# A decoder layer on one core: the 20 products without a reader left out, and the orders of all five engines anew

## The chip, the cores and the metric

One core of a Trainium2 chip runs the whole program. The metric is the device time of one execution, in microseconds (us). The kernel before took 357.85 us, the median of three runs (357.31 to 359.12).

## The reference

A layer of a decoder works on `x`, 16 sequences of 128 tokens with 128 channels, all in f32. It has three parts, each with a layer normalisation ahead of it and its result added to `x`:

```
# 1. time mixing (RWKV): three projections of x and of x one token earlier, then a scan over the tokens
key, value, receptance = k_in @ wk.T, v_in @ wv.T, sigmoid(r_in @ wr.T)
out[t] = (e1*num + e2*v) / (e1*den + e2)      # num, den and a running maximum are carried from token to token
x = x + (receptance * out) @ wo.T
# 2. cross attention: 16 heads of 8 channels, 77 context rows of 96 channels for each sequence
x = x + softmax(q @ k.T * scale, masked) @ v @ Wo
# 3. eight experts, all computed; entmax gates
gates = entmax_bisect(x @ Wr + br);  h = relu(x @ W1[e] + b1[e]);  y = h @ W2[e] + b2[e]
x = x + sum over e of gates[:, e] * y
```

## The kernel before

The work is cut in two ways. The time mixing goes by eight chunks of two sequences (`CHUNKS`), numbered 0 to 7. The attention goes by single sequences, and the experts by five groups of 2, 2, 4, 4 and 4 sequences (`SIZES`), numbered 0 to 4. A name like `scores 0 7` below is the step `scores` of group 0, part 7. Each sequence has four parts of scores.

Each engine works off a list of steps written out by hand. The table `PLACES` gives each kind of step of each engine the places of its parts in that engine's list, and `program(engine)` sorts them. So the numbers of the table are the order, and nothing else is. Engines wait for each other through semaphores, and each engine issues strictly in its order: a step that must wait holds up everything behind it on its engine.

The steps that matter here:

- TensorE: `turn` (transposes by the identity, L1254: `turn 0` and `turn 1` of the chunks of the time mixing, `turn 2` of the sequences for the experts), `key`, `value`, `receptance` (L1265 and L1266, a product with the current and one with the previous token), `scores` (L1328), `turn_probs` (L1337), `probs_v` (L1354 and L1358), `turn_heads` (L1371), `attended` (L1377), `hidden` (L1405 to L1407, an f32 product in three parts `w_lo`·`x_hi`, `w_hi`·`x_lo`, `w_hi`·`x_hi`), `down` (L1433 to L1435, likewise) and `gated` (L1447, transposes of the experts' result).
- TensorE also has the step `warm` (L1364). It multiplies the identity by the first 256 columns of the packed constants into `bank_y`. Nobody reads the result, it waits for nothing, and nobody waits for it. `bank_y` is first read after `down 0` has written it.
- VectorE (DVE): the statistics (`stats`, L939, L942) and normalisations (`norm`, L960), the scans and the arithmetic of the time mixing (L984 to L1070), the maxima of the scores and their subtraction (`peak` L1122, `scores` L1131), the attention's division (`weigh`, L1141, L1145), its addition to the residual (`attended`, L1152), `x_lo` (`turn 2`, L973, on which the first `hidden` of a group waits), the gates, and the addition of the gated experts (`gated`, L1221).
- ScalarE (ACT): moves from PSUM, exponentials, `hid_hi` and `hid` (L846, L850). GpSimd (POOL): the low parts of weights and hidden values (`w_lo` L624, `hid_lo` L638) and the reciprocal roots of the normalisations (`rstd`, L649). SyncE issues all DMAs.

The step `warm` in the code, and the loop that runs each list:

```
def warm():
    mm(bank_y[:, 0:2 * P], ident, pk[:, 0:2 * P], start=True, stop=True)
...
for st in orders["tensor"]:
    if st[0] in run:
        run[st[0]](st)
```

Of the kernel before, what the change touches and what calls it, by code (L numbers as in the profile page):

```python
# [113 lines left out]
def group_of(i):  # L114
# [7 lines left out]
        "load": (0, 3, 6, 9, 13, 14, 16, 17, 18, 22, 23, 31, 33, 34, 35, 38),  # L122
        "replicate": (1, 2, 4, 11, 15, 20, 21, 27, 28, 49, 52, 56, 57, 67, 68, 73),
        "keys": (5, 8, 12, 24, 30, 36, 37, 45, 47, 53, 54, 61, 65, 71, 74, 78),
        "stack": (7, 10, 19, 29, 32, 39, 42, 46, 48, 55, 58, 64, 66, 72, 75, 79),
        "query": (None, 25, 40, 43, 50, 59, 69, 76),
        "ask": (None, 26, 41, 44, 51, 60, 70, 77),
        "store": (62, 63, 80, 81, 82),
    },
    "gpsimd": {  # L130
        "stats0": (0, 1, 2, 3, 7, 8, 17, 18),
        "exponent": (None, 4, None, None, None, 10, None, None, None, 14, None, None, None, 22, None, None, None, 30,
            None, None, None, 98, None, None, None, 125, None, None, None, 134, None, None),
        "denominator": (5, 13, 21, 29, 73, 110, 128, 148),
        "split": (6, 9, 12, 15, 16, 19, 20, 24, 25, 26, 37, 44, 46, 51, 61, 72),
        "stats1": (11, 23, 47, 71, 93, 124, 144, 156),
        "stats2": (27, 28, 54, 55, 79, 88, 104, 107, 122, 139, 149, 153, 178, 187, 191, 195),
        "hidden": (31, 32, 33, 34, 35, 36, 38, 39, 40, 42, 43, 45, 48, 49, 50, 52, 53, 56, 57, 58, 59, 60, 62, 63,
# [9 lines left out]
    "scalar": {
        "turn0": (0, 8, 11, 25, 31, 41, 82, 339),
        "key": (1, 14, 21, 36, 68, 232, 293, 346),  # L150
        "value": (2, 10, 15, 38, 78, 265, 314, 358),
        "exp": (3, 4, 5, 6, 18, 20, 26, 27, 30, 37, 39, 40, 61, 62, 72, 73, 79, 80, 124, 161, 255, 264, 266, 273,
            327, 328, 330, 331, 354, 355, 373, 395),
        "receptance": (7, 22, 23, 35, 70, 270, 301, 353),
        "keys": (9, 16, 17, 55, 75, 113, 122, 208, 226, 278, 281, 329, 362, 408, 416, 462),
        "split": (12, 13, 19, 29, 32, 42, 44, 52, 54, 65, 69, 107, 112, 123, 141, 153),
        "turn1": (24, 63, 131, 193, 245, 334, 388, 429),
        "query": (28, 66, 136, 198, 249, 340, 392, 432),
        "scores": (33, 34, 46, 47, 50, 51, 57, 58, 91, 93, 97, 98, 108, 109, 114, 116, 166, 167, 174, 175, 179, 180,
            185, 187, 227, 228, 233, 234, 243, 247, 250, 252, 283, 286, 292, 296, 306, 307, 320, 321, 359, 368, 369,  # L160
            370, 376, 378, 389, 393, 417, 420, 437, 442, 443, 444, 465, 466, 471, 472, 481, 490, 496, 497, 506, 507),
        "turn_probs": (43, 45, 48, 49, 53, 56, 59, 60, 95, 96, 104, 105, 111, 115, 117, 118, 172, 173, 177, 178, 182,
            184, 195, 197, 230, 235, 242, 244, 248, 251, 254, 256, 285, 295, 297, 298, 311, 312, 324, 326, 361, 372,
            374, 379, 381, 382, 391, 401, 428, 440, 441, 449, 453, 454, 468, 470, 478, 480, 485, 498, 504, 505, 509,
            511),
        "turn_heads": (64, 67, 120, 132, 186, 209, 257, 267, 309, 344, 394, 405, 463, 493, 512, 522),
        "turn2": (71, 74, 144, 146, 205, 225, 271, 282, 332, 377, 404, 410, 484, 515, 521, 523),
        "hidden": (76, 77, 81, 83, 84, 85, 90, 92, 94, 103, 106, 110, 119, 121, 125, 130, 133, 134, 135, 142, 143,
# [1337 lines left out]
```

## Time and profile before

| what | value |
|---|---|
| median of three runs | 357.85 us |
| the profiled execution, its own time | 357.42 us |
| its span, first to last instruction | 355.6 us |
| TensorE busy | 330.1 us, 93% of the span |
| VectorE busy | 263.6 us, 74% |
| ScalarE busy | 285.7 us, 80% |
| GpSimd busy | 251.1 us, 71% |
| mean granted TensorE clock | 0.992 |

The time of the execution is 1.8 us above its span, which is what lies around the first and the last instruction. A busy share is a mean over the whole span. The start, the middle and the end of this program have different limits, so they must be read stretch by stretch. In the granted clock 1.00 is TensorE's full level of 2.4 GHz and 0.50 its lower one of 1.2 GHz.

### The profile page before, as it was taken

How to read it: one execution, taken by the hardware profiler on the slowest of the kernel's cores; microseconds unless marked ns; L12 is line 12 of the kernel's file. 1: busy time of each engine (PE TensorE's matmuls, PEld its weight loads, DVE VectorE, ACT ScalarE, POOL GpSimd, SP SyncE). 2: the span in 40 equal slices, each digit the busy share in tenths (PEclk: the TensorE clock that was granted, in tenths of full speed). 3: DMA queues.
4: the chain of work that ended last, by engine and by line, in shares of the span. 5: the costliest groups of instructions: out<-in, count | busy, mean ns of one | idle time of the engine just before them, and what ended most of it. 6: DMA issues, size and time to landing. Idle time of an engine off the chain costs nothing.

```text
span 355.6 us, 7197 instructions
## 1 busy us (share of the span) xinstructions
PE 330.1 (93%) x2058; PEld 287.8 (81%) x2058; DVE 263.6 (74%) x767; ACT 285.7 (80%) x653; POOL 251.1 (71%) x296
## 2 busy tenths in 40 slices
PE   3686898998989999999999999999999998999995
PEld 2464787898879999998888888888888886888884
DVE  6999999889898887889897867887445425857213
ACT  3345576988989998888988888879888984999993
POOL 2677675976986674666889657867576664899883
PEclk9899999999999999999999999999999999999998
DMA  6547284532511324233015033133011000000000
GB/s 193 119 139 165 72 181 123 132 84 77 146 7 49 99 69 107 53 84 64 3 46 136 21 64 89 23 78 100 30 48 47 0 2 0 1 31 1 3 0 30
DMA packets 32647, 24.16 MB, mean 68 GB/s; under 512 B 23136, under 2 KB 27584, under 8 KB 32608
## 3 DMA queue, kind: packets, MB, share of 16 engines
q1 hardware_dynamic: 32608, 23.70, 26.4%
q8 instruction: 17, 0.28, 0.3%
q14 instruction: 22, 0.18, 0.2%
HBM read 17.67 MB, written 6.01 MB: 67 GB/s over the span
## 4 chain that ended last, share of the span: by engine, by line
PE 69%; POOL 10%; DVE 9%; issue 7%; ACT 4%; DMA 1%; DVEq 0%; POOLq 0%; ACTq 0%
PE bank_z L1405 7%; PE bank_z L1406 7%; PE bank_y L1433 7%; PE bank_z L1407 7%; PE bank_y L1435 7%; PE bank_y L1434 7%; PE bank_o L1354 5%; POOL hid_lo L638 4%; PE bank_m L1337 4%; PE bank_m L1447 3%; PE bank_s L1328 2%; POOL rstd L649 2%; PE bank_o L1358 2%; POOL w_lo L624 2%; PE bank_m L1305 1%
## 5 line engine op out<-in xcount | busy, mean ns | idle before, releaser
L638 POOL TENSOR_TENSOR hid_lo<-hid,hid_hi 128x512 fp32r<-128x512 f32 (+1 forms) x160 | 171.7, 1085 | 54.4 <-ACT hid L850 51.2
L846 ACT ACTIVATE hid_hi<-bank_z,pk 128x512 fp32r<-128x512 f32 (+1 forms) x160 | 96.8, 605 | 13.6 <-PE bank_z L1407 7.0
L850 ACT ACTIVATE hid<-bank_z,pk 128x512 f32<-128x512 f32 (+1 forms) x160 | 96.8, 605 | 0.9 <-POOL hid_lo L638 0.7
L1405 PE MATMUL bank_z<-x_hi,w_lo 128*128 128x512 f32 (+1 forms) x160 | 62.3, 389 | 1.8 <-DVE x_lo L973 1.1
L1433 PE MATMUL bank_y<-hid_hi,w_lo 128*128 128x512 f32 (+1 forms) x156 | 60.1, 385 | 0.3 <-POOL hid_lo L638 0.2
L1221 DVE SCALAR_TENSOR_TENSOR resid<-bank_m,gates,resid 128x128 f32<-128x128 f32 x126 | 36.2, 344 | 27.0 <-PE bank_m L1447 26.5
L1406 PE MATMUL bank_z<-x_lo,w_hi 128*128 128x512 f32 (+1 forms) x160 | 56.1, 351 | 0.0
L1407 PE MATMUL bank_z<-x_hi,w_hi 128*128 128x512 f32 (+1 forms) x160 | 55.9, 349 | 0.0
L1435 PE MATMUL bank_y<-hid_lo,w_hi 128*128 128x512 f32 (+1 forms) x156 | 54.2, 347 | 0.0
L1434 PE MATMUL bank_y<-hid_hi,w_hi 128*128 128x512 f32 (+1 forms) x156 | 54.0, 346 | 0.0
L1122 DVE TENSOR_REDUCE smax<-bank_s 128x4 f32<-128x308 f32 x64 | 29.7, 471 | 17.3 <-PE bank_s L1328 17.2
L1354 PEld LDWEIGHTS bank_o<-vbd,probT 128*128 128x128 f32 x256 | 34.0, 192 | 1.4 <-ACT probT L828 0.2
L1405 PEld LDWEIGHTS bank_z<-x_hi,w_lo 128*128 128x128 f32 x160 | 30.3, 189 | 5.9 <-issue 2.3
L828 ACT ACTIVATE probT<-bank_m 128x256 f32<-128x256 f32 x64 | 27.3, 440 | 8.4 <-PE bank_m L1337 8.0
L1407 PEld LDWEIGHTS bank_z<-x_hi,w_hi 128*128 128x128 f32 x160 | 30.1, 188 | 4.3
L1354 PE MATMUL bank_o<-vbd,probT 128*128 128x18 f32 x256 | 32.7, 248 | 0.0
L1435 PEld LDWEIGHTS bank_y<-hid_lo,w_hi 128*128 128x128 f32 x156 | 29.3, 188 | 4.0
L1433 PEld LDWEIGHTS bank_y<-hid_hi,w_lo 128*128 128x128 f32 x156 | 29.5, 189 | 3.7 <-issue 0.5
L1406 PEld LDWEIGHTS bank_z<-x_lo,w_hi 128*128 128x128 f32 x160 | 30.4, 190 | 2.5
L1434 PEld LDWEIGHTS bank_y<-hid_hi,w_hi 128*128 128x128 f32 x156 | 29.6, 190 | 2.1
L819 ACT ACTIVATE prob<-gaps 128x512 f32<-128x512 f32 x64 | 27.6, 465 | 4.5 <-DVE gaps L1131 4.2
L1131 DVE TENSOR_TENSOR gaps<-bank_s,smax 128x308 f32<-128x308 f32 x64 | 29.7, 474 | 1.2
(147 smaller groups left out, 670.1 us busy)
## 6 DMA issues: line engine op xcount, KB each, us to landing
k_stack<-k_spill SPq DMA_DIRECT2D x16, 308.0 KB, 3.8
w_raw<-w SPq DMA_DIRECT2D x16, 256.0 KB, 3.0
q_stack<-q_spill SPq DMA_DIRECT2D x7, 384.0 KB, 3.5
k_stack<-k_spill SPq DMA_DIRECT2D x16, 154.0 KB, 3.9
q_spill<-q_parts SPq DMA_DIRECT2D x7, 256.0 KB, 2.2
k_spill<-k_parts SPq DMA_DIRECT2D x64, 19.2 KB, 1.7
resid<-x SPq DMA_DIRECT2D x8, 128.0 KB, 3.1
k_spill<-hid SPq DMA_DIRECT2D x3, 308.0 KB, 2.6
```

Of the source, the lines that this page charges most:

```text
L638: nc.gpsimd.tensor_tensor(hid_lo[:, i % HIDS, 0:n], hid[:, i % HS, 0:n], hid_hi[:, i % HIDS, 0:n].bitcast(F32), ALU.subtract).then_inc(hid ...
L846: nc.scalar.activation(hid_hi[:, i % HIDS, 0:n], z, ACT.Relu, bias=bias)
L850: nc.scalar.activation(hid[:, i % HS, 0:n], z, ACT.Relu, bias=bias).then_inc(hid_ready, 1)
L1122: done(st, v.tensor_reduce(smax[:, u % 2, :], s, AX_X, ALU.max))
L1221: ins = v.scalar_tensor_tensor(r, src[:, b * C:(b + 1) * C], gates[:, g % 2, b, e:e + 1], r, ALU.mult, ALU.add)
L1354: ins = mm(outputs()[:, at], probT[:, n % 3, k * P:(k + 1) * P], vbd[:, i % 3, at], start=(q == 0 and k == 0), stop=False)
L1405: mm(z, w1_lo[:, at], hi, start=True, stop=False)
L1406: mm(z, w1_hi[:, at], lo, start=False, stop=False)
L1407: mm(z, w1_hi[:, at], hi, start=False, stop=True).then_inc(z_full, 1)
L1433: mm(y, w2_lo[:, at], hi, start=(s % FT == 0), stop=False)
L1434: mm(y, w2_hi[:, at], hi, start=False, stop=False)
L1435: ins = mm(y, w2_hi[:, at], lo, start=False, stop=(s % FT == FT - 1))
```

## The change

`WARM` goes from 20 to 0, so the 20 products of L1364 are no longer issued. All 83, 229, 592, 677 and 464 other steps of SyncE, GpSimd, ScalarE, TensorE and VectorE are still there, each once. Their numbers in `PLACES` are new: on TensorE 469 of the 677 now stand at another place, on VectorE 324 of 464, on ScalarE 338 of 592, on GpSimd 76 of 229 and on SyncE 61 of 83. The mean move is about two places and the longest is 28 (on ScalarE). Nothing else of the code changes. One line of the table is gone, so every line number behind it is lower by one in the changed kernel.

```diff
-WARM = 20
+WARM = 0
...
     "tensor": {
-        "turn0": (0, 6, 10, 20, 24, 35, 85, 389),
-        "warm": (1, 2, 9, 17, 26, 27, 29, 30, 31, 36, 37, 38, 42, 51, 59, 60, 61, 72, 78, 87),
...
+        "turn0": (0, 4, 7, 16, 19, 25, 68, 363),
...
     "vector": {
...
-        "weigh": (83, 96, 142, 152, 196, 211, 245, 250, 284, 316, 359, 369, 408, 425, 438, 444),
+        "weigh": (83, 94, 145, 151, 194, 208, 247, 250, 284, 315, 358, 369, 410, 429, 436, 444),
```

The first place is TensorE's list from the end of the second sequence's attention up to the transposes for the experts of group 0. `probT` and `prob` are probabilities, `heads` the attention's result. Before:

```order
L1364 MATMUL bank_y<-pk 128x256 x3
L1337 MATMUL bank_m<-pk,prob 128x128 x5
L1354 MATMUL bank_o<-vbd,probT 128x18 x2
L1358 MATMUL bank_o<-vbd,probT 128x72
L1254 MATMUL bank_m<-pk,xn_mix 128x128 x2
L1354 MATMUL bank_o<-vbd,probT 128x18 x2
L1371 MATMUL bank_m<-pk,heads 128x128
```

Now, with every line number lower by one:

```order
L1336 MATMUL bank_m<-pk,prob 128x128 x5
L1253 MATMUL bank_m<-pk,xn_mix 128x128 x2
L1370 MATMUL bank_m<-pk,heads 128x128
L1353 MATMUL bank_o<-vbd,probT 128x18 x4
L1357 MATMUL bank_o<-vbd,probT 128x72
```

The three products without a reader ahead of the last five transposes of probabilities are gone, and the transpose of the chunk (`xn_mix`) and that of the first heads stand ahead of the last `probs_v`.

The second place is VectorE's list from the second division of the attention (`rsum`, `heads`) to the second `x_lo`, the last thing that the first `hidden` waits for. Before:

```order
L1045 TENSOR_TENSOR ta<-ta,tb 128x256
L1053 SCALAR_TENSOR_TENSOR tb<-er,tc 128x256
L1141 RECIPROCAL rsum<-bank_o 128x16
L1145 TENSOR_TENSOR heads<-bank_o,rsum 128x128
L1152 TENSOR_TENSOR resid<-resid,bank_m 128x128
L1096 TENSOR_TENSOR q_parts<-bank_m,q_parts 128x256
```

Now:

```order
L1140 RECIPROCAL rsum<-bank_o 128x16
L1144 TENSOR_TENSOR heads<-bank_o,rsum 128x128
L1151 TENSOR_TENSOR resid<-resid,bank_m 128x128
L938 BN_STATS bn<-resid 128x6
L941 BN_AGGR mv<-bn 128x2
L1095 TENSOR_TENSOR q_parts<-bank_m,q_parts 128x256
L1044 TENSOR_TENSOR ta<-ta,tb 128x256
L1052 SCALAR_TENSOR_TENSOR tb<-er,tc 128x256
L959 TENSOR_SCALAR xn_mix<-resid,mv,rstd 128x128
```

Two operations of the time mixing (`ta`, `tb` of chunk 2) moved from ahead of the attention's division to behind it, and a normalisation of chunk 6 (`xn_mix`), which stood behind `x_lo`, now stands ahead of it.

The third place is TensorE's list where the experts of the last group begin. `xn_attend` is the last sequence's transpose and `bank_z` the first `hidden` of group 4. Before:

```order
L1433 MATMUL bank_y<-hid_hi,w_lo 128x512
L1434 MATMUL bank_y<-hid_hi,w_hi 128x512
L1435 MATMUL bank_y<-hid_lo,w_hi 128x512
L1254 MATMUL bank_m<-pk,xn_attend 128x128
L1405 MATMUL bank_z<-x_hi,w_lo 128x512
```

Now:

```order
L1253 MATMUL bank_m<-pk,xn_attend 128x128
L1432 MATMUL bank_y<-hid_hi,w_lo 128x512
L1433 MATMUL bank_y<-hid_hi,w_hi 128x512
L1434 MATMUL bank_y<-hid_lo,w_hi 128x512
L1404 MATMUL bank_z<-x_hi,w_lo 128x512
```

The last `down` of group 3 moved from ahead of that transpose to behind it. On VectorE the four additions of one `gated` of group 3 (L1221) moved at the same place from behind the last `x_lo` to ahead of the last `xn_attend`.

## Rows read from the trace of the kernel before

**Rows 1.** The page: busy time by engine; granted clock in 40 slices, in tenths.

```profile
PE 330.1 (93%) x2058; PEld 287.8 (81%) x2058; DVE 263.6 (74%) x767; ACT 285.7 (80%) x653; POOL 251.1 (71%) x296
PEclk9899999999999999999999999999999999999998
```

**Rows 2.** Busy time by stretch: stretch, its length, busy PE, PEld, DVE, ACT, POOL, PEclk, DMA share.

```profile
5.20:15.90 10.70, 6.81 (x28) 5.44 (x29) 10.04 (x50) 4.00 (x11) 4.43 (x8) 0.99 0.69 181
15.90:19.10 3.20, 2.85 (x9) 1.86 (x8) 2.99 (x9) 0.49 (x2) 1.72 (x2) 0.50 0.04 11
19.10:39.70 20.60, 14.88 (x73) 11.31 (x73) 20.09 (x50) 10.23 (x27) 16.23 (x20) 1.00 0.61 153
39.70:60.50 20.80, 19.28 (x128) 16.49 (x128) 19.82 (x60) 14.25 (x41) 12.16 (x16) 1.00 0.49 118
60.50:104.00 43.50, 40.13 (x309) 36.98 (x308) 39.43 (x122) 38.79 (x107) 36.44 (x48) 1.00 0.39 99
120.00:296.00 176.00, 175.84 (x1116) 155.85 (x1114) 127.01 (x364) 155.12 (x348) 122.59 (x131) 1.00 0.23 56
```

**Rows 3.** Line L1364 alone, by stretch: length, busy PE and PEld with their instructions.

```profile
5.20:39.70 34.50, 6.06 (x18) 4.13 (x18) 0.95 0.58 149
39.70:60.50 20.80, 5.39 (x20) 3.45 (x20) 1.00 0.49 118
60.50:104.00 43.50, 0.59 (x2) 0.31 (x2) 1.00 0.39 99
```

**Rows 4.** TensorE in order of time, first 61 us: start, us, operation, idle before.

```profile
6.42 1.92 PE L1364 MATMUL bank_y<-pk 128*128 128x256 f32 x4
8.12 0.97 PE L1265 MATMUL bank_m<-xT,w_now 128*128 128x256 f32 x2
...
13.86 0.44 PE L1254 MATMUL bank_m<-pk,xn_mix 128*128 128x128 f32 x2 [2.60 <-DVE xn_mix L960]
14.83 0.42 PE L1303 MATMUL bank_m<-ctx,w 96*128 96x77 f32 x2 [0.53 <-ACT er L766]
...
17.14 1.06 PE L1364 MATMUL bank_y<-pk 128*128 128x256 f32 x2
...
34.17 1.03 PE L1364 MATMUL bank_y<-pk 128*128 128x256 f32 x4
...
35.89 1.46 PE L1364 MATMUL bank_y<-pk 128*128 128x256 f32 x6
...
39.71 0.67 PE L1265 MATMUL bank_m<-xT,w_now 128*128 128x256 f32 x2 [1.49 <-ACT er L766]
```

**Rows 5.** The chain that ended last, pieces at L1364: start, us, what.

```profile
41.17 1.30 PE bank_y L1364 x6
...
50.52 1.39 PE bank_y L1364 x6
```

**Rows 6.** VectorE in order of time, 52 to 61 us.

```profile
53.47 0.41 DVE L1045 TENSOR_TENSOR ta<-ta,tb 128x256 f32<-128x256 f32 x1
53.99 0.43 DVE L1053 SCALAR_TENSOR_TENSOR tb<-er,tc 128x256 f32<-128x256 f32 x1
...
55.59 0.43 DVE L1096 TENSOR_TENSOR q_parts<-bank_m,q_parts 128x256 fp32r<-128x256 f32 x1 [0.34 <-ACT q_parts L795]
...
60.21 0.26 DVE L973 TENSOR_TENSOR x_lo<-bank_m,x_hi 128x128 fp32r<-128x128 f32 x1
...
61.74 0.33 DVE L960 TENSOR_SCALAR xn_mix<-resid,mv,rstd 128x128 f32<-128x128 f32 x1
```

**Rows 7.** All engines in order of time, 299 to 301 us.

```profile
299.02 0.39 PE L1433 MATMUL bank_y<-hid_hi,w_lo 128*128 128x512 f32 x1
...
299.18 0.35 DVE L960 TENSOR_SCALAR xn_attend<-resid,mv,rstd 128x128 f32<-128x128 f32 x1 [0.95 <-POOL rstd L649]
...
300.71 1.12 DVE L1221 SCALAR_TENSOR_TENSOR resid<-bank_m,gates,resid 128x128 f32<-128x128 f32 x4
...
301.05 0.47 PE L1405 MATMUL bank_z<-x_hi,w_lo 128*128 128x512 f32 x1 [1.06 <-DVE x_lo L973]
```

More of the change, by code:

```diff
@@ L121 @@
     "sync": {
[L122 to L128, printed above, removed]
+        "replicate": (0, 3, 4, 7, 18, 19, 26, 30, 40, 47, 49, 50, 51, 65, 66, 73),
@@ L129 @@
+        "load": (1, 2, 8, 10, 12, 14, 15, 16, 17, 21, 22, 28, 29, 31, 33, 37),
+        "keys": (5, 9, 11, 25, 32, 35, 36, 45, 48, 55, 57, 58, 64, 71, 74, 78),
+        "stack": (6, 13, 20, 27, 34, 41, 42, 46, 52, 56, 59, 60, 68, 72, 75, 79),
+        "query": (None, 23, 38, 43, 53, 61, 69, 76),
+        "ask": (None, 24, 39, 44, 54, 62, 70, 77),
+        "store": (63, 67, 80, 81, 82),
     },
     "gpsimd": {
-        "stats0": (0, 1, 2, 3, 7, 8, 17, 18),
-        "exponent": (None, 4, None, None, None, 10, None, None, None, 14, None, None, None, 22, None, None, None, 30,
-            None, None, None, 98, None, None, None, 125, None, None, None, 134, None, None),
@@ L134 @@
[L134 to L138, printed above, removed]
[4 rows of a table removed]
+        "stats0": (0, 1, 2, 3, 6, 9, 10, 25),
+        "exponent": (None, 4, None, None, None, 11, None, None, None, 15, None, None, None, 22, None, None, None, 30,
+            None, None, None, 96, None, None, None, 123, None, None, None, 141, None, None),
@@ L143 @@
+        "denominator": (5, 14, 19, 29, 73, 109, 129, 148),
+        "split": (7, 8, 13, 16, 17, 18, 20, 23, 24, 27, 37, 42, 46, 50, 52, 70),
+        "stats1": (12, 21, 47, 72, 91, 126, 144, 157),
+        "stats2": (26, 28, 55, 58, 80, 88, 104, 105, 122, 137, 149, 154, 178, 187, 191, 195),
+        "hidden": (31, 32, 33, 34, 35, 36, 38, 39, 40, 41, 43, 44, 48, 49, 51, 53, 54, 56, 57, 59, 60, 61, 62, 63,
[4 rows of a table added]
             177, 179, 180, 181, 182, 183, 184, 185, 186, 188, 189, 190, 192, 193, 194, 196, 197, 198, 199, 200, 201,
@@ L145 @@
             224, 225, 226, 227, 228),
-        "support": (41, 77, 114, 164, 207),
+        "support": (45, 74, 115, 166, 207),
     },
     "scalar": {
[L149 to L154, printed above, removed]
@@ L168 @@
-        "hidden": (76, 77, 81, 83, 84, 85, 90, 92, 94, 103, 106, 110, 119, 121, 125, 130, 133, 134, 135, 142, 143,
[7 rows of a table removed]
-        "down": (86, 87, 88, 89, 99, 100, 101, 102, 126, 127, 128, 129, 137, 138, 139, 140, 148, 149, 150, 151, 157,
[5 rows of a table removed]
+        "turn0": (0, 8, 12, 28, 30, 41, 84, 329),
+        "key": (1, 14, 21, 36, 69, 232, 295, 342),
+        "exp": (2, 3, 7, 9, 18, 19, 25, 26, 33, 35, 37, 38, 61, 64, 68, 71, 81, 82, 124, 153, 262, 263, 265, 266,
+            328, 330, 338, 339, 353, 383, 384, 392),
@@ L182 @@
+        "hidden": (76, 77, 79, 80, 83, 85, 92, 95, 96, 98, 99, 110, 111, 121, 123, 131, 133, 135, 140, 143, 144, 146,
[7 rows of a table added]
+        "down": (86, 87, 88, 89, 104, 105, 106, 107, 127, 128, 129, 130, 136, 137, 138, 139, 149, 150, 151, 152, 158,
[5 rows of a table added]
             526, 527, 535, 536, 537, 538, 543, 544, 545, 546, 551, 552, 553, 554, 558, 559, 560, 561, 567, 568, 569,
@@ new lines @@
+        "key": (1, 8, 13, 23, 56, 246, 318, 372),
+        "receptance": (2, 14, 15, 22, 57, 291, 334, 383),
+        "value": (3, 6, 9, 24, 63, 284, 349, 394),
+        "context": (5, 10, 12, 43, 60, 104, 113, 218, 238, 292, 301, 352, 398, 454, 463, 517),
+        "mixed": (11, 30, 94, 140, 225, 357, 411, 459),
+        "turn1": (17, 48, 126, 200, 261, 368, 430, 479),
+        "query": (18, 53, 133, 205, 265, 371, 436, 488),
+        "scores": (20, 21, 26, 27, 31, 32, 38, 39, 67, 70, 77, 79, 84, 86, 91, 96, 160, 163, 167, 168, 173, 177, 180,
+            184, 234, 235, 243, 244, 248, 250, 255, 263, 296, 297, 304, 307, 321, 326, 340, 343, 390, 392, 397, 400,
+            406, 409, 414, 415, 457, 458, 472, 473, 482, 489, 500, 504, 519, 531, 537, 539, 548, 549, 554, 556),
@@ new lines @@
+        "turn_heads": (49, 54, 117, 123, 191, 217, 280, 287, 337, 382, 435, 450, 520, 560, 578, 595),
+        "attended": (52, 55, 122, 127, 194, 223, 283, 290, 347, 389, 438, 453, 530, 574, 584, 596),
+        "turn2": (58, 59, 141, 144, 212, 237, 294, 308, 365, 417, 448, 461, 550, 588, 593, 601),
+        "hidden": (61, 62, 64, 66, 71, 74, 76, 83, 85, 87, 90, 97, 99, 107, 108, 120, 121, 128, 132, 135, 137, 142,
[7 rows of a table added]
+        "router": (65, 148, 316, 475, 605),
+        "down": (69, 72, 73, 75, 78, 82, 89, 93, 102, 103, 106, 118, 124, 125, 129, 130, 134, 138, 139, 145, 150,
[7 rows of a table added]
```

128 lines of the change are left out of this document (57 added, 71 removed), and 66 rows, old and new, of the table PLACES.

## The prediction, made before the changed kernel was run

> **What bounds the kernel now.** The page comes first. TensorE is busy for 330.1 of 355.6 us, VectorE for 263.6 [rows 1]. That makes TensorE the bound of the whole, and the 20 products look like its load. The means hide where, so the next view is the busy time by stretch [rows 2]. From 120 to 296 us TensorE has 0.16 us of idle time in 176.00. From there on every us of TensorE's work left out would be a us won, but none of the 20 products lies there. All 40 of their records lie ahead of 104 us: 18 of them from 5.2 to 39.7 us, 20 from 39.7 to 60.5, and 2 behind that [rows 3]; a product has two records.
>
> In the stretches where they lie the picture is another. VectorE is busy for 10.04 + 2.99 + 20.09 + 19.82 = 52.94 of the 55.3 us from 5.2 to 60.5, so it is idle for 2.36 us in all. TensorE is busy for 6.81 + 2.85 + 14.88 + 19.28 = 43.82 us there, the products included [rows 2]. The end of that stretch matters: the second `x_lo` is made at 60.21 us on VectorE [rows 6], and the first `hidden` of the experts waits for it. Only from there on does TensorE have enough to do. It is idle for 43.50 - 40.13 = 3.37 us from 60.5 to 104, and then hardly any more. So the time is, in short, the moment of the first `hidden`, plus the TensorE work behind it, plus the idle time in it. Ahead of that moment VectorE sets the pace.
>
> The last view is the chain. It says something else for 41 to 52 us: it runs through TensorE there, over two runs of six records of L1364, 1.30 and 1.39 us [rows 5]. Both engines are nearly full in that stretch, and the chain names just one of them.
>
> **The change, part by part.** What a product costs: six records start at 35.89 us and the next instruction of another line at 37.19 (1.46 us with the overlap), and the four at 34.17 us take 1.03, so a record occupies about 0.215 us and a product 0.43. The first four records stand from 6.42 to 8.12 us, 0.43 us a record, and so do those at 17.14 (1.06 us for two) [rows 4]: there a product costs 0.85 us. The sum is 17 x 0.43 + 3 x 0.85 = 9.9 us of TensorE's time.
>
> 1. The nine products ahead of 39.7 us. TensorE is idle around them anyway: 2.60, 0.53 and 1.49 us in waits for VectorE and ScalarE [rows 4], and VectorE sets the pace with 1.9 us of idle time in 34.5 us. The two at 6.42 us delay the first `key` by up to 1.7 us (it starts at 8.12), but VectorE, for which it is made, is idle for just 0.66 us from 5.2 to 15.9 us [rows 2]. I take 0. Bound of the gain: VectorE's idle time.
>
> 2. The ten from 39.7 to 60.5 us, 10 x 0.43 = 4.3 us of TensorE. VectorE has 20.80 - 19.82 = 0.98 us of idle time there [rows 2], and every step of its list up to the second `x_lo` must still be done. The new order helps at one place and takes back at another. `ta` and `tb` of chunk 2 (0.41 and 0.43 us, some 0.8 together) no longer stand ahead of the second division of the attention, so that the division, its transpose, the product with Wo and the normalisation can begin 0.8 us earlier. But they stand ahead of `x_lo` all the same, and with them one more normalisation, `xn_mix` (0.33 us, 0.25 of it not beside its neighbour) [rows 6]. For VectorE as a bound the sum is +0.25 us. What can be won is idle time, such as the 0.34 us ahead of `q_parts` [rows 6]. Between +0.25 (nothing won) and 0.25 - 2.36 = -2.1 (all idle time gone) I take -0.5 us, the near end, since idle time in a chain of waits seldom goes away altogether.
>
> 3. The last product, behind 60.5 us: TensorE is 92% busy there, so most of its 0.43 us counts. I take -0.4 (bounds 0 and -0.43).
>
> 4. The begin of the last group's experts. Before, TensorE waits 1.06 us for the last `x_lo`. The last `down` of group 3, three parts (the first starts at 299.02, TensorE's next idle time begins at 299.98 with the transpose behind them), about 0.23 us each, now stands behind the transpose and fills 0.7 us of this wait. On VectorE the four additions (1.12 us) now stand ahead of the last `xn_attend`, in a gap of 0.95 us, and may push it back by 0.1 us [rows 7]. Sum -0.6. Bounds: -0.7, and +0.4 if the additions run fully behind that gap.
>
> 5. All other places of the orders. A step moves by two places on the mean. The 3.37 us of idle time from 60.5 to 104 can shrink, and the 0.16 us from 120 to 296 [rows 2] can only grow. I take 0 for both together, with bounds of -1.5 and +2.
>
> 6. The clock. It is at 0.50, the lower of its levels (1.2 GHz), from 15.9 to 19.1 us [rows 2]. Ahead of that fall TensorE had been idle for 2.60 and 0.53 us of the time since 11.3 us [rows 4]; the rise followed 2.85 us of work in 3.20 [rows 2]. From 34.2 to 39.7 us ten records of the product, 2.1 us, are what fills TensorE ahead of an idle 1.49 us [rows 4]. Without them that stretch looks like the one ahead of the fall, and I expect a second fall near 36 to 40 us. A low stretch as long as the known one, 3.2 us, costs 1.6 us of TensorE's work. From 39.7 to 60.5 TensorE has 20.80 - 19.28 + 4.3 = 5.8 us of room without the products, so one such stretch is hidden. I take 0 (bounds: 0, and 1.6 for each low stretch that falls on the path). The Trainium skill (TensorE: Matmul & The Clock Gate, Part 1: The HAM clock gate) has the lower level as the default, which sustained activity releases and idling brings back; by that rule the products serve as activity, and leaving them out speaks against this change. The trace agrees in that its one fall before the end follows an idle stretch.
>
> Sum: 0 - 0.5 - 0.4 - 0.6 + 0 + 0 = -1.5 us, made against the profiled execution: 357.4 us becomes 355.9. The median of the runs is 0.4 us higher, so the forecast there is 357.85 - 1.5, about **356.4 us**, 0.4% less. A measurement of this kernel can tell about 0.5% (1.8 us) from no change: below 356.1 is faster, above 359.6 slower.
>
> **The rivals.**
>
> - TensorE sets the pace from 40 to 60 us, as the chain has it [rows 5]. Then the 4.3 us come off, or at least the 2.7 us of the two pieces that it names. With steps 3 and 4 that is -3.7 to -5.3, and the time 352.6 to 354.2. For it speaks the chain, and that TensorE is 93% busy there. Against it VectorE's 0.98 us of idle time [rows 2], which such a gain would have to overrun; only VectorE operations that get shorter could allow it.
> - The clock falls more than once, and this time on the path. Slower: the attention of group 0 goes from engine to engine, and each of its products lasts twice as long in a low stretch. Two low stretches of 3.2 us on that path cost 3.2 us, against the 1.0 us of steps 3 and 4: 357.85 + 3.2 - 1.0 = 360.0. One stretch alone gives 358.4, no change; the second decides. For it speaks the thin work of TensorE without the products: 43.82 - 9.5 = 34.3 of 55.3 us. Against it: at the lower level the same work fills more time, and work of 2.85 in 3.20 us was followed by the rise.
> - The new orders open waits in the stretch that had none. A list that runs full for 176 us has nothing to gain. A new wait of 0.5 us at each of four or five places adds 2 to 2.5 us, and the time would be about 358.5. For it: 469 of TensorE's 677 steps moved, by up to 16 places. Against it: VectorE and ScalarE are 72% and 88% busy there, so a step too early on TensorE finds its input late only by little.
>
> **How the numbers follow.** Forecast with its small terms, 355.2 to 357.7: 0.45. TensorE's pace: 0.20. Low clock on the path: 0.20. New waits: 0.15. The forecast's own range lies on both sides of 356.1, so 0.19 of its 0.45 count as faster. With 0.19 of the first rival that is 0.38 faster. Slower takes 0.16 of the clock, 0.05 of the new waits and 0.03 of other ends of steps 4 and 5: 0.24. The rest, 0.38, is no change that can be told. The range reaches from 353.0, well into the first rival, to 360.3, just past the second.
>
> **What would show it.** Right: the first `hidden` begins between 59.4 and 60.9 us (60.5 before, by the end of the second `x_lo`), VectorE is busy for over 94% from 5 us to there, TensorE's idle time ahead of there grows by about the 9.5 us that the products took; the wait of 1.06 us near 300 us is below 0.5; TensorE's idle time from 120 to 296 us is below 1 us. Step 6 is right if one more low stretch shows between 34 and 45 us and the first `hidden` is no later for it. Wrong: a first `hidden` at 58.5 us or earlier (TensorE set the pace), or behind 61.5 us with the clock at 0.50 in a stretch ahead of it, or over 2 us of idle time of TensorE behind 120 us.

## The result and the profile after

The changed kernel takes 362.11 us, the median of four runs (361.76 to 364.0). Four runs of the kernel before beside it have a median of 357.89 us (357.31 to 359.12). The ratio is 1.0124 (95% interval 1.0099 to 1.0149), so the change costs 4.2 us, clear of the noise. Here and below a ratio leaves out runs more than 1.5% above the fastest of their kernel, and a median counts all runs. The forecast was 356.4 us with a range up to 360.3: wrong in sign, and outside its range.

The profiled execution took 362.27 us, with a span of 360.4 us and a mean granted clock of 0.976. The page of the changed kernel, busy time by engine and the clock in 40 slices, answers to [rows 1]:

```profile
PE 329.9 (92%) x2018; PEld 287.0 (80%) x2018; DVE 265.3 (74%) x767; ACT 285.8 (79%) x653; POOL 248.5 (69%) x296
PEclk9888999699999999999999999999999999999999
```

TensorE has 40 records less and is busy for the same time, since more of its work ran at the lower clock. The busy time by stretch of the changed kernel, with the columns of [rows 2]; the last four rows are its stretches at 0.50:

```profile
5.20:15.90 10.70, 6.15 (x14) 4.16 (x14) 9.32 (x49) 3.40 (x9) 3.52 (x8) 1.00 0.70 181
19.10:39.70 20.60, 14.75 (x64) 10.65 (x63) 18.89 (x47) 8.35 (x22) 15.32 (x19) 0.91 0.49 131
39.70:60.50 20.80, 16.12 (x101) 13.48 (x101) 19.62 (x58) 14.67 (x39) 11.95 (x17) 0.92 0.50 127
120.00:296.00 176.00, 175.93 (x1124) 156.78 (x1124) 128.87 (x368) 154.83 (x351) 121.50 (x132) 1.00 0.24 59
...
16.10:19.50 3.40, 3.31 (x12) 3.00 (x13) 2.62 (x8) 0.93 (x3) 1.68 (x3) 0.50 0.01 2
26.30:29.70 3.40, 3.27 (x9) 2.14 (x9) 3.30 (x11) 1.86 (x5) 2.71 (x4) 0.50 0.78 234
43.40:46.80 3.40, 3.40 (x16) 3.02 (x15) 3.06 (x8) 3.12 (x9) 1.73 (x2) 0.50 0.04 10
63.90:70.70 6.80, 6.35 (x26) 6.02 (x27) 3.47 (x12) 3.04 (x8) 2.66 (x5) 0.50 0.72 153
```

The full stretch from 120 to 296 us is as full as before (0.07 us of idle time). The loss is at the start. VectorE, which was nearly full there, is idle for 1.38 us of the first stretch and 1.71 of the third (0.66 and 0.51 before). Over all that lies ahead of the first `hidden` it is busy for 91%:

```profile
5.20:65.60 60.40, 41.74 (x196) 32.49 (x197) 55.06 (x168) 29.16 (x79) 35.65 (x50) 0.90 0.50 129
```

That is 5.3 us of idle time, where the kernel before had 2.36. TensorE of the changed kernel in order of time, from the wait of 4.16 us ahead of the fall at 43.4 us (it was 1.49 us before) to the experts:

```profile
42.47 0.67 PE L1264 MATMUL bank_m<-xT,w_now 128*128 128x256 f32 x2 [4.16 <-ACT er L765]
...
62.61 0.33 PE L1253 MATMUL bank_m<-pk,xn_attend 128*128 128x128 f32 x1 [1.87 <-DVE xn_attend L959]
...
64.35 0.68 PE L1302 MATMUL bank_m<-ctx,w 96*128 96x77 f32 x2 [1.42 <-DVE x_lo L972]
...
65.63 0.56 PE L1404 MATMUL bank_z<-x_hi,w_lo 128*128 128x256 f32 x1
```

The last row is the first `hidden`. It begins at 65.63 us. Before, it began here:

```profile
60.57 0.35 PE L1405 MATMUL bank_z<-x_hi,w_lo 128*128 128x256 f32 x1
```

So the first `hidden` is 5.06 us later and the span 4.8 us longer: the loss lies ahead of it. Two stretches make it late.

**At the start.** ScalarE of the changed kernel, 10 to 15 us, then VectorE:

```profile
13.42 0.72 ACT L775 ACTIVATE ex<-ex 128x256 f32<-128x256 f32 x2 [3.71 <-DVE ex L995]
...
14.31 0.38 ACT L757 ACTIVATE v_sb<-bank_m 128x256 f32<-128x256 f32 x1
```

```profile
14.79 0.42 DVE L1015 TENSOR_TENSOR ev<-ex,v_sb 128x256 f32<-128x256 f32 x1 [1.01 <-ACT v_sb L757]
...
15.54 0.60 DVE L959 TENSOR_SCALAR xn_mix<-resid,mv,rstd 128x128 f32<-128x128 f32 x2
```

ScalarE of the kernel before, same stretch:

```profile
10.43 0.38 ACT L758 ACTIVATE v_sb<-bank_m 128x256 f32<-128x256 f32 x1 [0.48 <-PE bank_m L1266]
...
13.38 1.03 ACT L776 ACTIVATE ex<-ex 128x256 f32<-128x256 f32 x3 [1.23 <-POOL ex L657]
```

The new order has the move of the values (`value 0`, the row of `v_sb`) behind two exponentials, which are not ready for 3.71 us. It is made 3.9 us later. The input that comes last is VectorE's own (L995): the statistics of three more chunks stand ahead of it, and it begins at 12.87 us, against 11.26 before. `weighted 0` on VectorE (L1015) needs it, waits 1.01 us, and stands ahead of the normalisation of chunk 1, which ends at 16.14 us and not at 13.80. That delay of 2.3 us is carried on: on VectorE `query 0` begins at 35.28 us against 32.81, the last `scores` of group 0 at 51.47 against 49.91.

**Ahead of the second `x_lo`.** ScalarE, VectorE and GpSimd of the changed kernel, 57 to 65 us:

```profile
57.88 0.63 ACT L711 ACTIVATE w_hi<-w_raw 128x512 fp32r<-128x512 f32 x1 [0.83 <-DMA w_raw<-w]
...
60.16 0.63 ACT L711 ACTIVATE w_hi<-w_raw 128x512 fp32r<-128x512 f32 x1 [1.06 <-DMA w_raw<-w]
...
61.27 0.27 ACT L740 ACTIVATE xT<-bank_m 128x128 f32<-128x128 f32 x1
```

```profile
61.81 0.74 DVE L959 TENSOR_SCALAR xn_attend<-resid,mv,rstd 128x128 f32<-128x128 f32 x1 [0.39 <-POOL rstd L648]
62.47 1.15 DVE L1029 TENSOR_TENSOR_SCAN ev<-ex,ev 128x258 f32<-128x258 f32 x1
63.54 0.52 DVE L1061 RECIPROCAL tc<-tb 128x64 f32<-128x64 f32 x1
63.98 0.42 DVE L972 TENSOR_TENSOR x_lo<-bank_m,x_hi 128x128 fp32r<-128x128 f32 x2
```

```profile
55.57 1.27 POOL L623 TENSOR_TENSOR w_lo<-w_raw,w_hi 128x512 fp32r<-128x512 f32 x1 [2.99 <-ACT w_hi L711]
58.48 0.56 POOL L648 TENSOR_TENSOR rstd<-var_e,half_neg 128x1 f32<-128x1 f32 x1
59.01 1.27 POOL L623 TENSOR_TENSOR w_lo<-w_raw,w_hi 128x512 fp32r<-128x512 f32 x1
60.83 0.95 POOL L648 TENSOR_TENSOR rstd<-var_e,half_neg 128x1 f32<-128x1 f32 x1
```

The splits of expert weights (`w_hi`, `w_lo`) moved back on ScalarE and GpSimd. One `w_lo` stands between the two roots (`rstd`) of the normalisations that the experts wait for. Another, at 55.57 us, began at 50.35 before. So its buffer comes free 5.2 us later, the load that follows into it lands only at 60.1 us, and ScalarE waits 1.06 us for it ahead of the moves for the experts. On VectorE a scan and a reciprocal stand ahead of both `x_lo`, which end at 64.40 us; before it was 60.47.

The end of group 3 went as forecast. TensorE of the changed kernel, the first `hidden` of group 4, which waits 0.36 us and not 1.06:

```profile
306.10 0.47 PE L1404 MATMUL bank_z<-x_hi,w_lo 128*128 128x512 f32 x1 [0.36 <-DVE x_lo L972]
```

### The profile page after: what moved, and what is told of

Its sections match the earlier page's. It is cut to its first block, busy times and chain, and to the rows that moved or that the text cites. A ratio compares the mean times of both kernels' runs of the same rounds, so it can differ in the third digit from the quotient of the medians.

```text
span 360.4 us, 7117 instructions
## 1 busy us (share of the span) xinstructions
PE 329.9 (92%) x2018; PEld 287.0 (80%) x2018; DVE 265.3 (74%) x767; ACT 285.8 (79%) x653; POOL 248.5 (69%) x296
## 4 chain that ended last, share of the span: by engine, by line
PE 75%; DVE 12%; POOL 5%; issue 4%; ACT 2%; DMA 1%; DVEq 0%; POOLq 0%; ACTq 0%
PE bank_z L1404 8%; PE bank_z L1405 7%; PE bank_z L1406 7%; PE bank_y L1432 7%; PE bank_y L1434 7%; PE bank_y L1433 7%; PE bank_o L1353 6%; PE bank_m L1336 5%; PE bank_m L1446 3%; POOL hid_lo L637 3%; PE bank_s L1327 2%; PE bank_o L1357 2%; PE bank_m L1264 2%; PE bank_m L1304 2%; PE bank_m L1265 2%
## 5 line engine op out<-in xcount | busy, mean ns | idle before, releaser
L1404 PE MATMUL bank_z<-x_hi,w_lo 128*128 128x512 f32 (+1 forms) x160 | 64.1, 401 | 0.7 <-DVE x_lo L972 0.4
L1406 PEld LDWEIGHTS bank_z<-x_hi,w_hi 128*128 128x128 f32 x160 | 30.7, 192 | 4.3
```

The lines of the kernel that those rows point to most:

```text
L1404: mm(z, w1_lo[:, at], hi, start=True, stop=False)
L1406: mm(z, w1_hi[:, at], hi, start=False, stop=True).then_inc(z_full, 1)
```

## The experiments

Each kernel was timed beside the kernel before on its chip, whose median lay between 357.82 and 357.91 us each time (17 to 23 runs). Where a list of steps is changed by single moves, the code takes a step out and puts it in ahead of another one:

```diff
+    for st, ahead_of in MOVES.get(engine, ()):
+        steps.remove(st)
+        steps.insert(steps.index(ahead_of), st)
```

**First: the products or the orders?**

`after_warm` puts the 20 products back into the new order of TensorE, each at its old depth in the list.

```diff
+WARM_AT = (1, 1, 7, 14, 22, 22, 23, 23, 23, 27, 27, 27, 30, 38, 45, 45, 45, 55, 60, 68)
...
+    if engine == "tensor":
+        for j, n in reversed(list(enumerate(WARM_AT))):
+            steps.insert(n, ("warm", j))
```

> The new orders with the 20 products put back at the same depth of TensorE's list (ahead of the steps of the same index as before). Theory 'clock' (the products kept TensorE at its full level; without them it was at 0.50 for 3.4 us at 26.3, 3.4 us at 43.4 and 6.8 us at 63.9 us): those three stretches go, the first hidden comes back to about 61 us, and the time is 356.5 to 358.5 us. Theory 'orders' (ScalarE's split 8 comes 5 us later, so the load of the weights of split 10 and with it ScalarE's turn 2 are late, and GpSimd's split 9 stands between the two roots of the first group): the first hidden stays at 63 us or later, and the time stays at 360.5 to 362.5. If both count about alike: 359.5 to 360.5.

Measured: 364.32 us (6 runs, 362.23 to 365.99), ratio 1.0177 (1.0141 to 1.0213), above what any of the theories had. The new orders are slow by themselves, and with the products by 2.2 us more than without, a difference whose two intervals still touch. Its windows where the changed kernel had two of its low stretches, and its own low stretch:

```profile
26.30:29.70 3.40, 2.68 (x12) 2.08 (x12) 3.32 (x10) 1.64 (x5) 2.57 (x4) 1.00 0.65 189
43.40:46.80 3.40, 3.39 (x24) 2.98 (x22) 3.05 (x8) 2.72 (x8) 2.46 (x3) 1.00 0.06 15
64.70:71.60 6.90, 6.00 (x24) 5.67 (x25) 3.63 (x12) 2.91 (x8) 2.96 (x4) 0.51 0.67 146
```

The products do hold the clock at 26 and 43 us, and the kernel is slower all the same. The fall near 64 us comes with them too, so it is not the missing products that make it. The chains that ended last show why the kernel is slower. This kernel, pieces at equal steps and at the products (L1370):

```profile
23.89 0.33 DVE xn_mix L966
...
34.59 0.55 DVE q_stack L1088
...
43.24 1.30 PE bank_y L1370 x6
...
50.34 0.39 ACT probT L834
...
52.13 1.39 PE bank_y L1370 x6
```

The changed kernel, the same steps:

```profile
24.17 0.33 DVE xn_mix L959
...
28.88 1.09 PE bank_m L1264 x2
...
35.28 0.55 DVE q_stack L1081
...
50.35 0.39 ACT probT L827
```

From 42 to 54 us the chain of `after_warm` runs over 3.2 us of products (1.30, 1.39 and a piece of 0.53 at 48.65 us). In the changed kernel it runs over TensorE at 0.50 instead, at 28.88 us and from 43.4 on. Its lag behind `after_warm` grows from 0.28 to 0.69 us over the first low stretch. Over the second it makes up just those 0.69 us, though it is spared 1.83 us of products. An estimate from these pieces is therefore 0.4 and 1.1 us for the two low stretches: they lie on the path, and the products that would prevent them cost more.

`before_nowarm` leaves the products out of the old orders, and changes nothing else.

```diff
-WARM = 20
+WARM = 0
```

> The orders of before with the 20 products alone left out. Theory 'clock': the same low stretches open as in the changed kernel, time 360.5 to 362.5 us. Theory 'orders': no loss, even a small gain as the prediction had it (VectorE sets the pace), 356.5 to 358 us. Both: about 359 to 360.

Measured: 363.36 us, the median of 12 runs from 355.51 to 366.14. The runs differ by their clock: 355.51 us at a mean of 0.984, 358.34 at 0.976, 363.3 to 363.4 at 0.953, 364.6 to 366.1 at 0.948 to 0.958. The ratio, 1.0007 (0.9966 to 1.0047), rests on four of the twelve runs and shows no loss; the median is 5.5 us up. So the loss is not one of every run. What every run has is a lower clock: 0.984 at most, where the 17 runs of the kernel before beside it have 0.988 at least. In the old orders the products are what keeps the clock up. The profiled run, 358.5 us of span, shows where it falls without them:

```profile
14.20:21.00 6.80, 5.95 (x18) 4.63 (x19) 6.51 (x21) 2.81 (x9) 3.29 (x4) 0.50 0.17 57
38.10:41.50 3.40, 3.32 (x11) 2.53 (x11) 3.37 (x9) 1.94 (x7) 1.58 (x3) 0.50 0.36 91
51.70:65.40 13.70, 12.04 (x41) 9.40 (x41) 10.93 (x31) 5.99 (x20) 6.29 (x10) 0.50 0.38 95
```

`head_before_tail_after` takes the old list of each engine, products included, up to the first `hidden` (on VectorE up to the second `x_lo`), and the new order for all that stands behind it.

```diff
-        "turn0": (0, 6, 10, 20, 24, 35, 85, 389),
+        "turn0": (0, 6, 10, 20, 24, 35, 87, 383),
```

> On each engine the order of before up to the first hidden, with the products, and the new order behind it. Theory 'all of the loss lies ahead of the first hidden, and what the new orders gain near 300 us is real (the wait of 1.06 us falls to 0.4)': 356.8 to 357.5 us, the first hidden where it was at 60.6 us. Rival 'the new orders open waits in the middle': 358.5 or more.

Measured: 356.31 us (7 runs, 355.48 to 357.31), ratio 0.9955 (0.9933 to 0.9976), a little below the range expected. The new order is better by 1.5 us behind the first `hidden`, and worse by 8.0 us ahead of it (364.32 against 356.31, both with the products). A part of the 1.5 us is step 4's wait near 300 us:

```profile
301.30 0.47 PE L1345 MATMUL bank_z<-x_hi,w_lo 128*128 128x512 f32 x1 [0.36 <-DVE x_lo L913]
```

**Second: which lists of the head?** Each of three kernels is `head_before_tail_after` with the new head on some engines. A line of each:

```diff
# hybrid_tensor_new_head
-        "turn0": (0, 6, 10, 20, 24, 35, 87, 383),
+        "turn0": (0, 6, 10, 20, 23, 34, 87, 383),
# hybrid_vector_new_head
-        "weighted": (16, 40, 67, 100, 122, 253, 310, 355),
+        "weighted": (13, 41, 66, 104, 122, 253, 310, 355),
# hybrid_others_new_head (ScalarE, GpSimd, SyncE)
-        "value": (2, 10, 15, 38, 78, 267, 315, 357),
+        "value": (5, 11, 16, 40, 78, 267, 315, 357),
```

> The mixed orders (old up to the first hidden, new behind, products in, 356.3 us) with TensorE's list up to the first hidden in the new order, all other engines' in the old. Theory 'TensorE's moves are harmless': 356 to 357. Rival: its scores and transposes of probabilities that stand two places off wait for input that the other engines make in the old order, 358 or more.

> The same with VectorE's list alone in the new order up to x_lo. Theory 'VectorE's list carries most': 359 to 362. Theory 'spread over the engines': 357.5 to 358.5.

> The same with the lists of ScalarE, GpSimd and SyncE alone in the new order up to the first hidden. They hold the misplaced value 0 (1.3 us alone) and splits (0.8 us alone). Theory 'those two are all of it': 357.8 to 359. Over 360: something else on these lists.

Measured: 356.50 us (6 runs), ratio 0.9961 (0.9947 to 0.9975), for TensorE's; 359.42 us (12), 1.0033 (1.0009 to 1.0057), for VectorE's; 360.77 us (6), 1.0096 (1.0063 to 1.0128), for the other three's. Against 356.31 that is +0.2, +3.1 and +4.5 us. The sum of 7.8 comes close to the 8.0, but the two large terms are each uncertain by about 1 us. TensorE's new head, the list in which most steps moved, is free where the other lists are the old ones. The last kernel is past the "over 360" of its expectation: on the lists of ScalarE, GpSimd and SyncE more counts than `value 0` and the splits.

**Third: which places?** First each suspect put into the kernel before.

`before_start_late`: on ScalarE `value 0` ahead of the third exponential (`exp 0 2`), behind the second, which waits for GpSimd; on VectorE `weighted 0` ahead of the normalisation of chunk 1.

```diff
+    'scalar': ((('value', 0), ('exp', 0, 2)),),
+    'vector': ((('weighted', 0), ('norm', 0, 1, 0)),),
```

> The kernel before with one thing of the new orders alone, at the start: on ScalarE value 0 stands behind the exponential of chunk 0 that waits for GpSimd, and on VectorE the product that needs that value (weighted 0) stands ahead of the normalisation of chunk 1. The products stay in. Theory 'one misplaced step at the start costs what the trace shows there': ScalarE's value 0 moves from 10.4 to about 14.3 us, the normalisation from 13.5 to about 15.8, the rest of the start is 1.5 to 2.4 us later and 1 to 2 us of it arrive at the end: 359 to 360 us. Rival 'VectorE has room and takes it up again before the first hidden': 357.5 to 358.3.

Measured: 359.18 us (11 runs), ratio 1.0037 (1.0020 to 1.0054): +1.4 us. ScalarE of this kernel shows `value 0` at the same late time as in the changed kernel (14.31 us), though here the exponential ahead of it waits for GpSimd and not for VectorE:

```profile
14.02 0.42 ACT L786 ACTIVATE ex<-ex 128x256 f32<-128x256 f32 x1 [1.22 <-POOL ex L667]
14.34 0.37 ACT L768 ACTIVATE v_sb<-bank_m 128x256 f32<-128x256 f32 x1
```

`before_splits_late`: the splits 8 and 9 later on ScalarE, 9 between the two roots on GpSimd.

```diff
+    'scalar': ((('split', 9), ('key', 4)), (('split', 8), ('query', 1)),),
+    'gpsimd': ((('split', 9), ('stats', 2, 0, 1)),),
```

> The kernel before with another thing of the new orders alone, ahead of the experts: on ScalarE split 8 stands behind turn_heads 0 0 and split 9 behind turn_heads 0 1, and on GpSimd split 9 stands between the two roots of group 0. The products stay in. Theory 'these wait for weights and hold up the second x_lo': GpSimd's second root moves from 57.6 to 59 to 60.5 us, x_lo and the first hidden are 1 to 3 us later, and the time is 359 to 361 us. Rival 'the low clock made those waits': 357.5 to 358.5.

Measured: 358.63 us (11 runs), ratio 1.0029 (1.0015 to 1.0042): +0.8 us, less than expected. The wait of ScalarE for the load has come, 0.92 us at 59.27 us, as in the changed kernel (1.06).

```profile
59.27 0.63 ACT L722 ACTIVATE w_hi<-w_raw 128x512 fp32r<-128x512 f32 x1 [0.92 <-DMA w_raw<-w]
```

`before_vector_late`: VectorE's list between the second division and the second `x_lo` as in the new orders.

```diff
+    'vector': ((('numerator', 2, 1), ('weighted', 3)), (('receive', 2), ('weighted', 3)),
+        (('norm', 0, 6, 1), ('attended', 0, 1)), (('weighted', 3), ('norm', 2, 0, 1)),
+        (('scan_den', 3), ('norm', 2, 0, 1)), (('inverse', 2, 1), ('turn', 2, 0, 0)),
+        (('scan_num', 3), ('turn', 2, 0, 0)),),
```

> The kernel before with VectorE's list alone changed, between the second division of the attention and the second x_lo, to the way it stands in the new orders: ta and tb of chunk 2 behind the division, a normalisation of chunk 6 ahead of the second addition to the residual, and the scan of the numerator and a reciprocal ahead of the two x_lo. The same work up to x_lo but for 0.25 us. Products in. Theory 'VectorE's order inside the chain counts, not its sum': the additions ahead of the last addition to the residual and ahead of x_lo put work between the links of a chain that goes from engine to engine, and x_lo is 1 to 2.5 us later, the time 358.6 to 360. The prediction's own view (VectorE is full, only the sum counts): 357.5 to 358.2.

Measured: 359.11 us (12 runs), ratio 1.0040 (1.0022 to 1.0059): +1.2 us. Each of the three is clear and small.

Then the same places mended in the new orders.

`after_moves` has the splits 8 and 9 earlier on ScalarE and GpSimd and no products; `after_moves_warm` the same with the products.

```diff
+    'scalar': ((('split', 8), ('keys', 1, 1)), (('split', 9), ('query', 1)),),
+    'gpsimd': ((('split', 9), ('stats', 2, 0, 0)),),
```

> The changed kernel with three steps moved back to where they stood before: split 8 and split 9 on ScalarE ahead of keys 1 1 and of query 1, and split 9 on GpSimd ahead of the first root of the experts. No products. Theory 'orders': the wait of 1.06 us for the weights on ScalarE goes and the second root is ready 1 us sooner, the first hidden starts at 62 to 63.5 us in place of 65.6, and TensorE idles less there: 358.5 to 360 us. Theory 'clock': those waits are where TensorE stands still ahead of the long low stretch, but the lost time is that of the low level, which then opens all the same: 361.5 to 362.5.

> Both: the three steps moved back and the 20 products in. Either theory: the kernel is back at 356.5 to 358 us. If the two causes add, its gain on the changed kernel is the sum of the two single gains; if they are one chain (waits open the idle stretch in which the clock falls), it is less than their sum.

Measured: 363.38 us (6 runs, 360.83 to 367.73), ratio 1.0127 (1.0093 to 1.0161), and 362.69 us (6 runs), 1.0125 (1.0098 to 1.0153). Both miss their expectations, the second by 5 us: both theories had the kernel back at 356.5 to 358. Without the products the mended order gains nothing: the profiled run was at 0.50 from 53.1 to 70.2 us. With them it gains 1.6 us on `after_warm`, not all.

`after_both_warm` adds to `after_moves_warm` the mended start.

```diff
+    'scalar': ((('value', 0), ('exp', 0, 0)), (('receptance', 0), ('value', 0)),
...
+    'vector': ((('norm', 0, 1, 0), ('weighted', 0)), (('norm', 0, 1, 1), ('weighted', 0)),),
```

> The new orders with both places mended (value 0 and the normalisation of chunk 1 early, split 8 and split 9 early, on ScalarE, GpSimd and VectorE) and the 20 products in. Theory 'these two places are the loss, the rest of the new orders is as good as the old': 357 to 359 us, about 5 below the same kernel without the first mend (362.7). If the orders lose in many small places: 360 to 362.

Measured: 360.38 us (6 runs), ratio 1.0087 (1.0062 to 1.0113): 2.3 us less. The two places are not the whole loss.

`after_three_warm` adds VectorE's old list from the second division to the second `x_lo`, by these moves behind the two of the start.

```diff
+        (('numerator', 2, 1), ('weigh', 0, 1)), (('receive', 2), ('weigh', 0, 1)),
+        (('query', 1), ('stats', 2, 0, 0)), (('weighted', 3), ('attended', 0, 1)),
+        (('norm', 2, 0, 0), ('inverse', 2, 0)), (('stats', 2, 0, 1), ('norm', 2, 0, 0)),
+        (('inverse', 2, 1), ('norm', 2, 0, 1)), (('turn', 2, 0, 0), ('scan_num', 3)),
+        (('scan_den', 3), ('turn', 2, 0, 0)), (('norm', 0, 6, 1), ('maximum', 4)),),
```

> The new orders with products and three places mended: the two of the run before last (360.4 us) and VectorE's list between the division and the second x_lo as it was. Theory 'the chain to x_lo on VectorE is the rest': 357 to 358.5 us, x_lo 2 us earlier than in that run (65.5). Rival 'the rest lies on TensorE's or ScalarE's list': 359.2 to 360.4.

Measured: 358.56 us (12 runs), ratio 1.0019 (1.0006 to 1.0033): 1.8 us less. The three mends take back 5.8 of the 8.0 us. The other 2.2 us of the new head were not traced to a place. With the waits mended the low stretch near 64 us is gone as well; this kernel's clock from 61 to 72 us:

```profile
61.00:72.00 11.00, 9.39 (x66) 8.11 (x65) 10.13 (x24) 9.19 (x28) 8.42 (x11) 1.00 0.45 115
```

`after_both_warm` has 1.00 there too, while `after_moves_warm`, without the mended start, still has a low stretch of some 3.4 us from 64.7 us. So that fall follows the waits ahead of the first `hidden`.

**Fourth: what are the products worth, and why?** On the best base, `head_before_tail_after`.

```diff
# hybrid_without_first4
-WARM = 20
+WARM = 16
-        "warm": (1, 2, 9, 17, 26, 27, 29, 30, 31, 36, 37, 38, 42, 51, 59, 60, 61, 72, 78, 88),
+        "warm": (26, 27, 29, 30, 31, 36, 37, 38, 42, 51, 59, 60, 61, 72, 78, 88),
# hybrid_without_last11
-WARM = 20
+WARM = 9
# hybrid_short_products
-                mm(bank_y[:, 0:2 * P], ident, pk[:, 0:2 * P], start=True, stop=True)
+                mm(bank_y[:, 0:16], ident, pk[:, 0:16], start=True, stop=True)
```

> Old orders up to the first hidden, new ones behind it (356.3 us with all products), and the first four products left out, those ahead of 20 us. Theory 'the early products are idle filling': the clock is lower for longer ahead of 20 us and the time stays at 356 to 357. Theory 'they hold the clock too': over 357.5.

> The same mixed orders with the first nine products in and the eleven from 36 us on (of the second run of three, 4.7 us of TensorE) left out. Theory 'the late products keep the clock where the attention runs through TensorE': a low stretch of 3.4 us or more opens between 36 and 65 us in most executions, times of 357 to 362 that differ from run to run. Theory 'TensorE sets the pace from 40 us on' (first rival of the prediction): 352 to 354 us. Theory 'VectorE sets the pace': 355.5 to 356.5.

> The same mixed orders with all 20 products in place, but on 16 columns in place of 256, so that each occupies TensorE for about a tenth of the time. Theory 'it is the time for which they fill TensorE that holds the clock': like no products at all, wide from run to run, the granted clock 0.95 to 0.98 and a median of 358 to 363. Theory 'an instruction in the queue now and then does': the clock stays at 0.99 and the 7 us of saved work bring 353 to 356.

Measured: without the first four 355.33 us (6 runs, 353.65 to 356.95), ratio 0.9923 (0.9894 to 0.9951), below both of its theories. This is the fastest version, 2.6 us ahead of the kernel before; the 1.0 us to its own base is less sure, as the intervals of the two overlap. Without the last eleven 361.41 us (6), 1.0098 (1.0077 to 1.0120). With all 20, but of 16 columns, 364.71 us (6), 1.0171 (1.0136 to 1.0205). The same window of the kernel without the last eleven and of the one with short products:

```profile
40.00:60.00 20.00, 17.66 (x90) 15.92 (x88) 14.32 (x42) 11.13 (x30) 10.02 (x11) 0.66 0.38 94
```

```profile
40.00:60.00 20.00, 20.00 (x92) 19.34 (x91) 14.44 (x37) 9.72 (x26) 8.57 (x10) 0.50 0.37 91
```

In both the clock falls while the attention of group 0 runs. There, with short products, TensorE at 1.2 GHz is busy for 20.00 of 20.00 us and VectorE only for 14.44: the engine that had room is now the bound. So a product's worth is the work that it gives TensorE. Products with little work in the same places did not hold the clock.

**All together.** The time can be cut at the first `hidden`. From the profiled runs, in us:

| kernel | first `hidden` | span | from there to the end |
|---|---|---|---|
| before | 60.57 | 355.6 | 295.0 |
| before_start_late | 62.51 | 357.8 | 295.3 |
| before_splits_late | 62.55 | 357.8 | 295.3 |
| before_vector_late | 62.78 | 357.3 | 294.5 |
| before_nowarm | 62.87 | 358.5 | 295.6 |
| head_before_tail_after | 62.36 | 355.5 | 293.1 |
| hybrid_without_first4 | 60.18 | 353.4 | 293.2 |
| hybrid_without_last11 | 66.39 | 359.5 | 293.1 |
| hybrid_short_products | 70.78 | 363.8 | 293.0 |
| hybrid_tensor_new_head | 61.51 | 354.7 | 293.2 |
| hybrid_vector_new_head | 63.67 | 356.1 | 292.4 |
| hybrid_others_new_head | 69.15 | 362.8 | 293.7 |
| after_three_warm | 63.49 | 356.5 | 293.0 |
| after_both_warm | 66.17 | 358.5 | 292.3 |
| after_moves_warm | 65.97 | 359.3 | 293.3 |
| after_moves | 67.32 | 361.5 | 294.2 |
| after_warm | 66.87 | 361.4 | 294.5 |
| the changed kernel | 65.63 | 360.4 | 294.8 |

Behind the first `hidden` the old order (the first five rows) takes 294.5 to 295.6 us. The new one takes 292.3 to 293.7, or 294.2 to 294.8 in the last three of its rows (`after_moves`, `after_warm`, the changed kernel), where 3 to 5 us of a low stretch lie behind that moment. In the changed kernel, then, the gain of about 2 us behind the first `hidden` is given back for the most part by the clock. Everything else is how late the first `hidden` is, from 60.18 to 70.78 us. A single profiled run can differ from its kernel's median by some 2 us (`hybrid_others_new_head` 362.8 us of span, median of its runs 360.77; `head_before_tail_after` had a low stretch of 6.8 us in its profile), so the medians carry the prices and the table the pattern.

## Why the prediction was wrong

The frame held: the time is the moment of the first `hidden` plus TensorE's work behind it. What was put into the frame was wrong.

**Step 5 failed** ("All other places of the orders", with "0 for both together, with bounds of -1.5 and +2"). It looked only behind 60.5 us, and there it was nearly right: with step 4 the new order gains 1.5 us. Ahead of the first `hidden` the new order costs 8.0 us, and no term of the sum stood for that beyond the mean move of two places. What hid it was the view that "VectorE sets the pace", so that only its sum of work counts. A nearly full engine shows where there is no room; it doesn't show that the new list can be run without waits. The forecast wanted VectorE busy for over 94% up to the first `hidden`; it is 91%, and its idle time went from 2.36 to 5.3 us. The trace of before had a warning: the exponentials at 13.38 us wait 1.23 us for GpSimd, and the new list of ScalarE has `value 0` behind one of them; VectorE's `weighted 0` needs that value and now stood ahead of a normalisation on which all the rest hangs. The reading looked at one place of VectorE's list, and at ScalarE's, GpSimd's and SyncE's lists not at all, which cost 4.5 us of the 8.0.

**Steps 1, 2 and 3** (0, -0.5, -0.4): -0.9 us forecast for what hangs on the products. In the new orders leaving them out gave -2.2 us (364.32 to 362.11). In the old ones it was +5.5 by the median (363.36), with runs on both sides. Step 2 failed in its premise too, that the products take time from TensorE alone. The prediction read two pieces of L1364 in the chain of the kernel before, 1.30 and 1.39 us. There are three more, of 0.43 us each at 43.28, 46.98 and 55.70 us: 4.0 us of products lay on the chain, almost all of the 4.3 in that stretch. Step 2 also sized VectorE's list ahead of `x_lo` by the sum of its work (+0.25 at worst); put alone into the kernel before, that list costs 1.2 us, as it is an order in a chain of waits and not a sum. In step 1, "1.9 us of idle time in 34.5 us" is 1.4 by the rows it stands on, and its 0 was too high in part: without the first four products the time is 1.0 us less (355.33 against 356.31). The scan that needs the first `key` begins at 9.68 us without them, and with them at 10.46 in that base and at 9.98 in the kernel before.

**Step 4** was right: -0.6 forecast with the wait of 1.06 us falling below 0.5; it is 0.36 us.

**Step 6** named one more fall near 36 to 40 us and took it as hidden. There are two, at 26.3 and 43.4 us, and they are not hidden: the chain runs over TensorE at 0.50 in both, for an estimated 0.4 and 1.1 us. It did not have the fall at 63.9 us, across the first `hidden`. By the table that one costs about 1.7 us (294.8 against some 293.1, the middle of those without). And its "5.8 us of room" fails in `hybrid_without_last11`, where the clock stays at 0.50 from 46.6 to 63.6 us and 5.1 us are lost. The Trainium skill (TensorE: Matmul & The Clock Gate, Part 1: The HAM clock gate) says that activity releases a throttle which is the default. The runs agree: the same kernel with products of 16 columns instead of 256 has its clock at 0.50 for 30.7 us in one piece, from 38.5 to 69.2.

One of the signs set out for "wrong" did show: a first `hidden` behind 61.5 us with the clock at 0.50 ahead of it. Each of the three rivals had a part of it. TensorE's pace was true from 40 to 56 us, but its gain was given back by the low stretches and outweighed by the waits. The low clock was on the path, at 26 and 43 us for want of products and at 64 us as a follower of the waits. New waits came, but at the start and not in the full stretch where that rival put them, and at over three times its price.

The medians split as 8.0 for the new head, -1.5 for the order behind it, -2.2 for the products left out: +4.3 us, against 4.2 measured. That they add up is no proof, as each term is the difference of two neighbours in one row of kernels; each has its own uncertainty of about 1 us. Of the 8.0 us, 5.8 are the three places, mended one on top of the other (2.3 the start, 1.6 the splits, 1.8 VectorE's list), and 2.2 stay open. Alone in the kernel before, these three places cost 1.4, 0.8 and 1.2 us. Why less than the mends gave back was not tried; some other wait may still have had slack for a part of it.

## What to carry to other kernels

When a table of orders changes, follow the chain to the first moment from which the bounding engine is full, and look in each of the other engines' lists for what moved behind a step that waits in the trace; a mean move of two places says nothing, and two moved steps cost 1.4 us, nearly all that the good part of the new orders gains. An engine that is full by its sum is no proof that an order is free. Work without a reader can be worth more than it costs where it keeps the clock up, and less where it stands in the chain, so look for it in the chain that ended last and try it in groups: here the first four products cost 1.0 us and the last eleven gave 5.1.
